# Four residual layers on one core: group statistics by a shuffle, in parts, and the layers' first pairs prepared early

## The edit

- The means over channel pairs no longer go through TensorE. VectorE swaps neighbouring partitions with a stream shuffle and adds; the operations are split into `group_front` (up to the variance) and `group_back` (after ScalarE's root), and they act on ranges of pairs: layer 0 in 0-3, 4-7, 8-15; layers 1 and 2 in 0-11, 12-15; layer 3 in 0-3, 4-11, 12-15. Each range has its own step in the work of the layer before (layer 3's last range in images 1 to 3 of layer 3).
- In layer 0 the small network for the expert weights runs by the same ranges; the statistics of pairs 8 to 15 are taken between pairs 1 to 4 of layer 0. The parameters are loaded in two pieces.
- `norm1` of pairs 0 and 1 is issued in layer 0 at pairs 13 and 14; `norm2` of pairs 0 and 1 ahead of layer 1's last clipping; layer 2's buffers no longer overlap those of layer 1.
- q, k, v of pair 0 and q, k of pair 1 are multiplied within layer 2 (steps 10, 11, 12, 14, 15) in PSUM banks 0 and 1. Their splits are all made by GpSimd; before, VectorE split those of pair 0.
- Layer 0 places its four products so that one VectorE addition covers both images of one half: three additions per pair in place of four. `bn_aggr` writes the statistics in place; a copy is gone.
- Layers 0 to 2 are written out pair by pair; the extra semaphore increments of the loops are gone.

```diff
+        STATS = {"0a": (0, 4), "0b": (4, 8), "0c": (8, 16), "1a": (0, 12), "1b": (12, 16), "2a": (0, 12), "2b": (12, 16),
+                 "3a": (0, 4), "4a": (0, 4), "3b": (4, 12), "4b": (4, 12), "3c": (12, 16), "4c": (12, 16)}
+        PRODUCTS = {10: "q", 11: "k", 12: "v", 14: "q", 15: "k"}
...
-            def group_stats(layer, mean, var, gm, gr, bank=7):
...
+            def group_front(name, source, gm):
+                span = STATS[name]
+                n = slice(*span)
+                link(v.stream_shuffle(flat(swapped, span), flat(source, span), [k ^ 1 for k in range(32)]))
+                v.tensor_tensor(flat(both, span), flat(source, span), flat(swapped, span), ALU.add)
+                link(v.tensor_tensor(dev[:, n], source[:, n, 0], swapped[:, n, 0], ALU.subtract))
+                v.tensor_scalar(gm[:, n], both[:, n, 0], 0.5, None, ALU.mult)
+                link(v.scalar_tensor_tensor(tmp[:, n], dev[:, n], 0.25, dev[:, n], ALU.mult, ALU.mult))
+                link(v.scalar_tensor_tensor(tot[:, n], both[:, n, 1], 0.5, tmp[:, n], ALU.mult, ALU.add))
+                v.tensor_scalar(tot[:, n], tot[:, n], EPS, None, ALU.add).then_inc(s_var, 1)
...
+            def l0(p):
+                if p == 0:
+                    group_back("0b", grstd)
+                    pool_inputs(1)
                 if p + 2 < NP:
-                    mix(p + 2, i)
+                    mix(p + 2)
+                if 1 <= p <= 4:
+                    early_stats(6 + 2 * p)
+                    early_stats(7 + 2 * p)
+                if p == 4:
+                    group_front("0c", mv, gmean)
+                    group_back("0c", grstd)
+                    pool_inputs(2)
+                if p == 12:
+                    group_front("1a", mv, gmean)
+                if p == 13:
+                    group_back("1a", grstd)
+                    norm1(0)
+                if p == 14:
+                    norm1(1)
...
+            for p in range(NP + 3):
+                if p == 2:
+                    group_back("2b", grstd)
+                if p in (7, 15):
+                    group_front({7: "3a", 15: "3b"}[p], mv, gmean)
+                if p in (8, 16):
+                    group_back({8: "3a", 16: "3b"}[p], grstd)
+                    second_front(*{8: ("3a", "4a"), 16: ("3b", "4b")}[p])
+                if p in (9, 17):
+                    group_back({9: "4a", 17: "4b"}[p], scale3)
+                    affine({9: "4a", 17: "4b"}[p])
+                if p == 9:
+                    tokens(0)
+                if p == 13:
+                    dve.wait_ge(s_pool, 1)
+                    dve.wait_ge(s_s, 3)
+                    tokens(1)
+                if 1 <= p < NP - 1:
+                    norm2(p + 1)
+                if p >= 3:
+                    add2(p - 3)
...
+            def product(p):
+                n = n_product(p)
+                pe.wait_ge(s_e2[0], 2 * (p + 1))
+                pe.wait_ge(s_taken, n)
+                pe.wait_ge(s_xs, 1 if n < 3 else 2)
+                if PRODUCTS[p] == "v":
+                    v_product(0)
+                else:
+                    qk_product("w" + PRODUCTS[p], 0)
...
-            pe.wait_ge(s_xs, 1)
-            qk_product("wq", 0)
-            qk_product("wk", 1)
-            free_place(2)
-            v_product(0)
...
+            for p in range(NP + 3):
+                l2(p)
+                if p == 0:
+                    l1_sum(NP - 1)
...
             for v in range(NM):
-                max_unit(0, v, v)
...
+                    max_unit(0, v, v)
```

More of the change, by code:

```diff
@@ L145, in build @@
         quant = [part([128, NG, T], BF16) for _ in range(4)]
+        xn2 = [part([128, T]) for _ in range(2)]
+        x_t = [part([TT, NT, 128]) for _ in range(2)]
+        row_dct = [part([128, T]) for _ in range(2)]
+        row_t = [part([TT, NT, 128]) for _ in range(2)]
+        l2_from = cut[0] - 2 * 2 * (T + NT * 128)
         cut[0] = 0
@@ L163, in build @@
         negm = part([NM, 2, 128], BF16)
+        probs = [part([TT, NH, CH]) for _ in range(2)]
         heads = [part([128, T]) for _ in range(4)]
@@ L195, in col @@
             return a[:, bass.ds(p, 1)]
-        def lin(f, s0, i, per):
-            return f(s0) if i is None else i * (f(s0 + per) - f(s0)) + f(s0)
+        s_par_l1 = sem("s_par_l1")
         s_par = sem("s_par")
@@ L348, in build, with stacked, nth_stats, group_of @@
         STACK_DMAS = 6
-        def stacked(im, n):
-            return 16 * (STACK_DMAS * n - (STACK_DMAS // 2 if im == 0 else 0))
+        def stacked(n):
+            return 16 * STACK_DMAS * n
         def n_pool(s):
-            return 9 * n_qk(s) - 8 + 2 * n_out(s)
+            return 9 * n_qk(s) + 2 * n_out(s)
         W_BANKS = (0, 1), (2, 7)
-        PAIR_LOOP = 4, NP // 2 - 3, 2
+        STATS = {"0a": (0, 4), "0b": (4, 8), "0c": (8, 16), "1a": (0, 12), "1b": (12, 16), "2a": (0, 12), "2b": (12, 16),
+                 "3a": (0, 4), "4a": (0, 4), "3b": (4, 12), "4b": (4, 12), "3c": (12, 16), "4c": (12, 16)}
+        def nth_stats(name):
+            return list(STATS).index(name) + 1
+        GROUPS = "abc"
+        def group_of(p):
+            return 0 if p < 4 else 1 if p < 8 else 2
+        FC1_PAIR, FC2_PAIR = {1: 1, 5: 2}, {2: 1, 6: 2}
+        PRODUCTS = {10: "q", 11: "k", 12: "v", 14: "q", 15: "k"}
+        def n_product(p):
+            return sum(t < p for t in PRODUCTS)
         def l3_steps(step):
             for s in range(B):
[L367 to L387, removed]
+                step(s)
         def stack(eng, done, to, im, of):
@@ L569, in low @@
                     ALU.subtract).then_inc(s_split, 1)
-            pair_steps(low, pool)
+            for p in range(NP):
+                low(p)
             pool.wait_ge(s_sumx, NP)
@@ L674, in _, with exponentials @@
-            act.wait_ge(s_init, 1)
-            act.wait_ge(s_mixed, 1)
-            pad(0, None)
-            act.wait_ge(s_mixed, 2)
-            act.wait_ge(s_w0, 16)
-            for p in range(2):
-                first_expert(p, None)
-            def l0(p, i):
-                act.wait_ge(s_aggt, lin(lambda q: q + 1, p, i, 2))
+                    xp(p).rearrange("p (y x) -> p y x", y=H), ACT.Identity,
+                    bias=col(shift0, p), scale=col(grstd, p)).then_inc(s_pad, 1)
+            def exponentials(g):
+                act.wait_ge(s_l0v, 4 * (g + 1))
+                a, b = STATS["0" + GROUPS[g]]
+                nc.scalar.activation(prob[:, a:b, :], logit[:, a:b, :], ACT.Exp).then_inc(s_l0s, 1)
@@ L713, in l1, with quantise @@
                     xn1[:, :].rearrange("p (y x) -> p y x", y=H), ACT.Copy).then_inc(s_hi, 1)
-                if p >= 1:
-                    quantise(p - 1, i)
-            def quantise(p, i):
+            roots("0a")
+            act.wait_ge(s_init, 1)
+            pad(0)
+            exponentials(0)
+            act.wait_ge(s_w0, 16)
+            for p in range(2):
+                first_expert(p)
+            for p in range(NP):
+                l0(p)
+            high(1)
+            def quantise(p):
                 for u in range(2 * NG):
-                    act.wait_ge(s_psum1, lin(lambda q: 8 * q + u + 1, p, i, 2))
+                    act.wait_ge(s_psum1, 8 * p + u + 1)
                     if 8 * p + u >= 4:
-                        act.wait_ge(s_quant, lin(lambda q: 8 * q + u - 3, p, i, 2))
+                        act.wait_ge(s_quant, 8 * p + u - 3)
                     nc.scalar.activation(halves(rounded[u % 4]), two(2 * (u % 2)), ACT.Identity,
@@ L724, in quantise, with copy2 @@
                                          ).then_inc(s_round, 1)
-            act.wait_ge(s_w1q, 1)
-            pair_steps(l1, act)
-            quantise(NP - 1, None)
-            roots(2)
-            def copy2(k, to, q, p, i):
-                act.wait_ge(s_t2[k], lin(lambda r: r + q - p + 1, p, i, 2))
+            for p in range(1, NP):
+                if p >= 2:
+                    high(p)
+                quantise(p - 1)
+                if p == 1:
+                    roots("1b")
+                if p == 14:
+                    roots("2a")
+            quantise(NP - 1)
+            def copy2(k, to, q):
+                act.wait_ge(s_t2[k], q + 1)
                 for b, (t0, t1) in enumerate(((0, 4), (4, NT))):
@@ L790, in take_mt @@
                 act.wait_ge(s_s, n + 1)
-                if not isinstance(img, int) or img > 0:
+                if img > 0:
                     act.wait_ge(s_negm, img)
@@ L845, in l3 @@
                         if what == 1 and s >= 1:
-                            take_heads(s - 1, 1, lin(lambda t: NW * t, s, i, 4))
+                            take_heads(s - 1, 1, NW * s)
+                        if what == 12 and s == 1:
+                            roots("3c")
+                        if what == 12 and s == 2:
+                            roots("4c")
                         if what == U_ACC0:
```

(209 more changed lines are left out.)

653 lines of the change are left out of this document (302 added, 351 removed).

## What the kernel has to compute

```python
def gn(v, G=32, eps=1e-5):                      # groups of 2 channels
    g = v.reshape(B, G, C // G, H, W)
    m = mean(g, (2, 3, 4)); s = var(g, (2, 3, 4))
    return ((g - m) / sqrt(s + eps)).reshape(v.shape)

# layer 0: a 3x3 convolution whose weights are mixed per image from 4 experts
prob = softmax((relu(mean(x, (2, 3)) @ fc1.T) @ fc2.T + fc2_b).reshape(B, 4, C) / sqrt(16), axis=1)
out0 = conv(x[b], einsum('ko,koihw->oihw', prob[b], weight))
# layer 1: 4 groups of 16 input channels, weights quantised to 0..3, positive and negative apart;
#          every partial sum is rounded and clipped to -128..127 by its scale, then added up
out1 = sum_g(lsq(conv(x_g, wq_p_g), s_p_g)) - sum_g(lsq(conv(x_g, wq_n_g), s_n_g))
# layer 2: a cosine transform of rows and of columns
out2 = einsum('bchv,kh->bckv', einsum('bchw,vw->bchv', x, D), D)
# layer 3: a group norm of its own, then attention over 784 tokens, 4 heads of 16
xs = (gn(x) * gn_w + gn_b) as tokens; q, k, v = split(xs @ w_proj.T + b_proj)
h = softmax(q k^T / 4) v @ w_out.T + b_out;  out3 = h * sigmoid(h) + xs
```

## Where the time went without the edit

| what | value |
|---|---|
| time, median of 3 runs (lowest to highest) | 1622.87 us (1622.33 to 1623.06) |
| profiled execution: its own time, span of the trace | 1624.22 us, 1621.3 us |
| TensorE busy | 1433.2 us (88%) |
| VectorE busy | 1250.0 us (77%) |
| ScalarE busy | 1051.3 us (65%) |
| GpSimd busy | 390.7 us (24%) |
| last part of x lands | 38.9 us after the start |
| mean granted TensorE clock | 0.959 of full speed |

### One profiled run, no edit

How to read it: one execution, slowest core, us unless ns; L and a number is a source line. 1 busy time by engine, 2 the same in 40 slices (tenths; PEclk the granted TensorE clock), 3 DMA queues, 4 the chain that set the end, 5 groups by cost and what they waited for, 6 DMA issues and landing times.

```text
span 1621.3 us, 53478 instructions
## 1 busy us (share of the span) xinstructions
PE 1433.2 (88%) x22818; PEld 776.2 (48%) x22818; DVE 1250.0 (77%) x2555; ACT 1051.3 (65%) x1466; POOL 390.7 (24%) x266
## 2 busy tenths in 40 slices
PE   0699589999696589999999999999999999999996
PEld 0466345555596125544445544544445444454442
DVE  5688577888577488887888888888878888888862
ACT  0344266666363117787777777777777777787786
POOL 0500011110300402044152241440431513404111
PEclk9999799999797569999999999999999999999998
DMA  9000266665000441633724535436347255363432
GB/s 221 1 1 0 35 104 106 107 106 91 1 0 1 100 101 7 111 66 61 123 36 92 111 21 118 90 39 122 55 71 122 26 103 100 31 120 68 61 22 27
DMA packets 58858, 112.56 MB, mean 69 GB/s; under 512 B 20456, under 2 KB 44904, under 8 KB 58520
## 3 DMA queue, kind: packets, MB, share of 16 engines
q1 hardware_dynamic: 58296, 108.20, 40.2%
q0 software_dynamic: 352, 1.30, 0.3%
HBM read 54.29 MB, written 26.10 MB: 50 GB/s over the span
## 4 chain that ended last, share of the span: by engine, by line
PE 52%; DVE 15%; DMA 11%; ACT 7%; SPq 6%; issue 4%; POOL 4%; DVEq 0%; ACTq 0%; POOLq 0%
PE ps L1021 22%; PE ps L1098 10%; DVE arena L1445 8%; PE ps L933 5%; PE ps L908 4%; DMA arena<-arena 4%; PE ps L948 4%; DMA k_dram<-arena 2%; ACT arena L843 2%; ACT arena L722 2%; PE ps L995 2%; DMA q_dram<-arena 2%; DMA x<-x_in 2%; SPq L407 2%; SPq L438 2%
## 5 line engine op out<-in xcount | busy, mean ns | idle before, releaser
L1445 DVE TENSOR_REDUCE arena<-ps 128x1 f32<-128x392 f32 x1600 | 802.2, 555 | 161.8 <-PE ps L1021 161.5
L843 ACT ACTIVATE arena<-ps 112x784 f32<-112x784 f32 x896 | 699.1, 822 | 181.7 <-PE ps L1021 176.9
L1021 PE MATMUL ps<-arena 112*32 112x392 bf16 (+2 forms) x13312 | 705.2, 334 | 43.6 <-ACT arena L843 17.4
L1021 PEld LDWEIGHTS ps<-arena 112*32 112x32 bf16 (+2 forms) x13312 | 342.9, 95 | 463.6 <-DVE arena L1445 133.7
L1098 PE MATMUL ps<-arena 112*32 112x392 f32 x3584 | 375.9, 492 | 0.3 <-ACT arena L843 0.3
L622 POOL TENSOR_TENSOR arena<-arena 128x784 f32<-128x784 f32 x31 | 58.0, 1872 | 562.9 <-DMA arena<-arena 562.9
L933 PE MATMUL ps<-arena 96*128 96x392 f16 x768 | 142.2, 336 | 21.5 <-DMA arena<-arena 16.0
L722 ACT ACTIVATE arena<-ps,magic,arena 128x784 f32<-128x784 f32 x128 | 128.1, 1004 | 36.9 <-PE ps L933 36.6
L1098 PEld LDWEIGHTS ps<-arena 112*32 112x32 f32 x3584 | 110.8, 110 | 40.0 <-ACT arena L843 1.0
L933 PEld LDWEIGHTS ps<-arena 96*128 96x128 f16 x768 | 67.4, 98 | 94.9 <-ACT arena L722 29.7
L908 PE MATMUL ps<-arena 64*64 64x392 f32 x1152 | 102.2, 501 | 1.5 <-ACT arena L688 1.5
(11 more groups left out here) (132 smaller groups left out, 1178.9 us busy)
## 6 DMA issues: line engine op xcount, KB each, us to landing
arena<-arena SPq DMA_DIRECT2D x256, 84.2 KB, 2.7
arena<-q_dram SPq DMA_DIRECT2D x64, 294.0 KB, 4.9
arena<-k_dram SPq DMA_DIRECT2D x62, 294.0 KB, 4.6
q_dram<-arena SPq DMA_DIRECT2D x48, 196.0 KB, 6.8
k_dram<-arena SPq DMA_DIRECT2D x45, 196.0 KB, 4.0
x<-x_in SPq DMA_DIRECT2D x8, 784.0 KB, 21.1
out<-x SPq DMA_DIRECT2D x16, 392.0 KB, 5.2
arena<-arena SPq DMA_DIRECT2D x124, 49.0 KB, 6.2
```

What stands on the lines that cost most here:

```text
L843: nc.scalar.activation(probs[w % 2][:, 2 * pair:2 * pair + 2, :], two(2 * place, rows=slice(0, TT)), ACT.Exp).then_inc(s_taken, 1)
L1021: last = nc.tensor.matmul(to[at:end, :], stationary[:, at:end], moving, start=start, stop=stop, tile_position=(0, at))
L1445: nc.vector.tensor_reduce(mx[img % 2][:, c, v:v + 1], scores, AX.X, ALU.max).then_inc(s_mf, 1)
```

## Timing with the edit

Run time went down by 3.9%.

The changed kernel took 1558.41 us (median of 4 runs, 1557.11 to 1563.02) against 1622.6 us of the kernel before: a ratio of 0.961, with a 95% interval of 0.9588 to 0.9631. Its profiled execution spans 1555.3 us, 66.0 us less than the 1621.3 us before.

A forecast was written before the change was run, and what follows sets the result against it. The prediction took TensorE to bound the steady parts, VectorE close behind, with the change acting mainly on idle seams. Terms -4 - 17 - 14 + 17 - 41 - 2 + 3 = -58 gave 1565 us, range 1543 to 1588.

The forecast's parts named there:

- Start and layer 0: Start to layer 0's last convolution: first convolution at about 35 us instead of 61.16, layer 0 ending only about 4 us sooner.
- that 22 us: Between layer 0's pairs: twelve pairs' statistics and two more group chains add some 22 us on VectorE, beyond the additions saved.
- Layer 0 to layer 1: TensorE's gap from 176.7 to 195.66 us nearly vanishes, 17 us off; layer 1 itself keeps its length.
- Layer 1 to the end of layer 2: Seam between layers 1 and 2, 14 us off; layer 2 itself grows by about 17 us.
- the early pairs: Seam from layer 1 to layer 2, from 411.3 to 425.19 us: 14 us off.
- those 17 us: Layer 2 grows about 17 us: five q, k, v products, some 2.5 us each with eviction, and two double group chains delaying VectorE.
- Layer 2 to the row maxima: Wait from last transform (514.2 us) to first row maxima (558.16), holding projections, splits and DRAM copies, almost gone: 41 us off.
- Row maxima: The row maxima themselves may gain 2 us from a TensorE that did not idle.
- Layer 3: Layer 3 may lose 3 us to the last group's statistics and their square roots among the exponentials.

## Looking back

### Why the prediction was right or wrong

**The main cause, and it was forecast.** The kernel is faster because three waits in which TensorE stood still (ahead of layer 0, between layers 0 and 1, and ahead of layer 3's row maxima) are shortened: what they waited for no longer waits for all 16 pairs. Undoing each alone costs: layer 1's first pairs prepared late, 20.2 us; all channel statistics ahead of layer 0, 17.5 us; the q, k, v products behind layer 2, 14.6 us. All three undone together cost 50.2 of the 64.2 us gained (1608.66 against 1558.41 us). The forecast of 1565 us, within 1543 to 1588, held at 1558.4. The agreement is in part luck, since errors of the terms offset each other: start and layer 0 together came out 12.7 us better than forecast, the row maxima and layer 3 together 3.7 us worse.

**Start and layer 0: right direction, the size wrong.** The forecast said that layer 0 would end only 4 us sooner, since VectorE would need some 22 us more between the pairs. It ended 16.7 us sooner. The mis-sized term is that 22 us: layer 0's convolutions grew by 13.2 us, from 115.5 to 128.7. With all statistics taken ahead they took 119.0 us, so the twelve pairs moved in cost 9.7. Two terms besides them are read from traces: the kernel before with its loops written out took 112.4 us for the same convolutions, 3.1 less, which the forecast left out; and the 119.0 us are still 6.6 more than that, of which 2.6 are the small network's products, now within layer 0, and 3.1 are TensorE idle at the two chains of group operations. The start was also 4 us earlier than estimated (31.3, not 35).

**Layer 0 to layer 1: right.** 17 us were forecast, 19.0 came off, and layer 1 kept its length (215.6 and 216.4 us). With the first pairs prepared late the gap was 16.6 us again.

**Layer 1 to the end of layer 2: nearly right in sum.** Forecast was 14 us off for the early pairs and 17 us on for products and statistics, 3 us net; measured was 5.0 us net. The traces give the parts. Writing the loops out took 4.65 us off (102.9 to 98.3), a term the forecast did not have. The products put 14.4 us on: with them behind layer 2 the stretch took 93.5 us, and 107.9 with them inside. In the run with late products the two chains of layer 3's statistics delayed the transforms by about 7.2 us, added up from the pairs that took longer than 4.63 us. What is left for the early pairs, with the shorter chain of statistics ahead of them, is 98.3 + 7.2 - 93.5, about 12 us off; no run changed them alone. So by this estimate the early pairs gave about 12 us, not 14, and the additions cost about 21.6 us, not 17; the loops, which the forecast left out, gave most of these 6.6 us back.

The forecast's parts of those 17 us were also mis-sized: the smaller part was the larger. It priced the five products at some 2.5 us each, 12.5 in all, which leaves 4.5 for the chains of statistics. In the trace a pair with a product takes 6.28 us in place of 4.63, so the five cost about 8.5. The other 6 of the 14.4 us come from GpSimd: its splits of q and k of pair 1, the last two products, run just when VectorE takes the second range of layer 3's statistics, and hold that chain. Between the end of a pair's statistics and VectorE's next addition lie 8.9 us, and 2.7 in the run with late products, where GpSimd has no splits yet. The first two lines are of the changed kernel, an operation of VectorE and the split beside it; the third is the same VectorE operation with late products (start, duration, engine, line, operation, tiles):

```profile
469.57 1.51 DVE L1259 TENSOR_TENSOR both<-mv_scaled,swapped 128x16 f32<-128x16 f32 x1
...
469.38 1.67 POOL L586 TENSOR_TENSOR arena<-arena 128x784 f32<-128x784 f32 x1
...
458.81 0.17 DVE L1263 TENSOR_TENSOR both<-mv_scaled,swapped 128x16 f32<-128x16 f32 x1
```

So the chains cost about 13 us (7.2 without the splits and 6 more with them) and the products' time on TensorE about 8.5. No run moved the splits alone.

The visible seam behind layer 1 has not gone: pair 2's normalisation still follows the last pairs' statistics, and TensorE worked in 8.3 of those 13.8 us.

**Layer 2 to the row maxima: right size, one reason too few.** The forecast was 41 us off and 40.9 came, from 44.0 to 3.1 us. It named the projections, splits and copies through DRAM that now run beside the transforms. They account for 26.4 us: with the products behind layer 2 the gap was 29.5 us. The other 14.5 us are layer 3's own statistics, which no longer stand between the last transform and the first projection (14.4 us apart in the kernel before without loops, 0 with late products). Since the products cost 14.4 us in layer 2, moving them is worth 12.0 us net up to the first maximum in the traces, and 14.6 us in the medians of the whole kernel, much less than the closed gap suggests.

**Row maxima: a term that failed.** 2 us were to come from a TensorE that had not idled. In the 42 us from the first maximum on, the granted clock is 0.51 before and 0.50 after, the lower level, with TensorE recorded busy in 40.15 of 41.8 us before and 39.6 of 41.9 us after. It had already fallen to that level while TensorE waited for VectorE at the end of layer 2. VectorE sets the pace of the maxima: 25 pairs of them take 23.75 us in either kernel. The maxima before, and the changed kernel at the end of layer 2 (TensorE's busy time is the second number, the granted clock the third from the end):

```profile
558.20:600.00 41.80, 40.15 (x361) 9.91 (x353) 39.89 (x86) 2.88 (x4) 9.41 (x8) 0.51 0.30 71
...
470.00:475.00 5.00, 0.00 (x0) 0.00 (x0) 4.90 (x8) 1.04 (x3) 3.55 (x3) 0.50 0.63 173
```

**Layer 3: 3 us more were forecast, 4.7 came.** Pairs 12 to 15 get their statistics during layer 3's images 1 to 3. The two square roots each put two table loads of 1.28 us between ScalarE's exponentials. VectorE's chain at 639 to 642 us holds TensorE for 2.5 us, and the granted clock of the 5 us around it is 0.77:

```profile
635.00:640.00 5.00, 3.99 (x77) 2.02 (x69) 4.86 (x11) 3.75 (x6) 4.18 (x3) 1.00 0.48 23
640.00:645.00 5.00, 2.76 (x32) 1.21 (x36) 3.80 (x13) 0.85 (x2) 0.00 (x0) 0.77 0.80 25
645.00:650.00 5.00, 5.00 (x96) 2.66 (x92) 4.82 (x11) 3.70 (x6) 1.87 (x1) 0.89 0.40 127
```

These are windows of the changed kernel, with TensorE's busy time as the second number of a row and the granted clock as the third from its end. The part from the first maximum to the end also differs by 4 us between traces of code that is the same there (1058.7 and 1063.1 us, the kernel before without and with loops), so the 4.7 us are no sharper than that.

**What stays open.** With the three overlaps undone the kernel was still 12.3 us faster than before. The trace of that run puts most of this at the gap ahead of the maxima (30.6 against 44.0 us) and at layer 2 (95.2 against 102.9 us), less what layer 0's convolutions and layer 3 take longer (120.1 against 115.5 us, and 4.7 us). Writing the loops out, alone, gave the kernel before 4.3 us (2.8 to 7.1 by its interval). No run changed layer 3's early statistics, layer 2's early pairs, the shuffle or the three additions alone, so their shares of the rest are read from traces and not shown by a run.

### What to carry to other kernels

Look for the times at which the limiting engine stands still between two layers, and ask of each thing it waits for how early its inputs exist: statistics of the first pairs were enough to start a layer 30 us sooner, even though the rest of them then made the layer 10 us longer. A closed gap isn't the gain: what was moved has to be priced where it now runs (26.4 us of gap for 14.4 us in layer 2), and that includes what it does to another engine: 6 of the 14.4 us are GpSimd's splits holding VectorE. Statistics that the next layer needs in parts are best taken in parts, with the last part as short as it can be.

### What the runs showed of the hardware

While GpSimd filled memory (four fills of 2.7 to 3.1 us, then four of 0.8 to 1.3), VectorE's tensor_scalar on 128x4 elements took 2.44 and 2.17 us, and without fills beside it 0.17; a tensor_tensor between them kept its 0.16. When the fills were moved by 27 us, the long operations moved with them. Beside GpSimd's splits, which read SBUF, a tensor_tensor on 128x16 elements took 1.51 us and ended with the split beside it (471.08 and 471.05 us); without splits it took 0.17.

The Trainium skill (SBUF — State Buffer, section "Who interferes with whom") says that VectorE and GpSimd share one pair of ports under an exclusive lock, that tensor_scalar can take it, and that a VectorE operation with two inputs in SBUF contends with a GpSimd operation that reads SBUF but not with one that only writes. By that rule the fills, which only write, hold tensor_scalar and leave tensor_tensor alone; the trace agrees, with 2.44 us against 0.16, and beside the splits, which read, with 1.51 us for a tensor_tensor.

The loops of the kernel before, with their register addresses and additional semaphore increments, cost about 0.4 us per pair in layer 2 (5.05 us with VectorE setting the pace, 4.63 us written out, where TensorE then sets it), which was enough to decide which of the two engines bounds the layer. Which part of the loop costs it, no run here shows.
